# Normalised rows transposed by DMA instead of TensorE, PSUM banks shared out anew, and the stages' orders changed

### What does this kernel compute?

```python
x = x + 0.5 * ffn(layernorm(x)); x = x + attn(layernorm(x)); x = x + 0.5 * ffn(layernorm(x))

def ffn(xf):                                    # d_ff = 16 groups of 64
    logits = einsum('bl,lxy->bxy', xf @ m1, m2) + mb
    pick = argmax(logits, -1)                   # one of the 64 columns of each group
    mid = relu(einsum('ai,aji->aj', xf, w1 columns picked))
    return einsum('aj,aji->ai', mid, w2 rows picked) + b2

def attn(x):                                    # 4 heads of 64, 64 slots
    q, k, v = silu(x @ Wq), silu(x @ Wk), x @ Wv
    f = log_sigmoid(x @ Wf) / 8;  s = 1 - exp(f)
    # for each time step: hk = hk*exp(f) + k s^T;  p = softmax(q*scale @ hk)
    #                     hv = exp(f)*hv + s v^T;  o = p @ hv
    return (rmsnorm(o) * g).reshape(b, t, 256) @ Wo
```

### What was edited?

In both feed-forward stages the four transposes on TensorE and the ScalarE copy out of PSUM are replaced by one DMA transpose of the tile's 128 x 512 float16 rows, issued from ScalarE's queue. PSUM that this frees is given to a second mid buffer in the fused stage. There q/k and v/f, which had a bank each, share one; v/f is computed first, and the low-rank product and the mask logits lie between the two. The orders of TensorE, ScalarE and VectorE in the fused stage are changed. In attention the logits and the read-out, which shared a bank, get banks of their own: the logits with the two columns of the decay, the read-out with its transposed output. There transposes of k and S come ahead of the logits, the state update behind the products, and the mask and the ScalarE copies earlier.

```diff
 
@@ -59,7 +60,8 @@
 def after_ring_dma(eng, sems, tile, lag=0):
 
     if tile.has(lag):
-        eng.wait_ge(sems[tile.ring], tile.seq * 16 + 16 * (1 - lag // 4))
+        back, ring = divmod(tile.ring - lag, 4)
+        eng.wait_ge(sems[ring], tile.quarter * 16 + 16 * (1 + back))
 
 
...
 
@@ -410,19 +412,17 @@
                                                self.xn_hl[:, t.slot, 0], ALU.mult,
                                                ALU.subtract).then_inc(self.low_made, 1)
 
-            def transpose(self, pe, t, xT_ps):
-                after(pe, self.low_made, t)
-                after(pe, self.xT_made, t, lag=1)
-                for part in range(2):
-                    for k in range(KD):
-                        at = (part * KD + k) * P
-                        last = nc.tensor.transpose(xT_ps[:, at:at + P],
-                                                   self.xn_hl[:, t.slot, part, k * P:(k + 1) * P], ident16[:, :])
-                last.then_inc(self.xT_done, 1)
-            def evacuate(self, act, t, xT_ps):
-                after(act, self.xT_done, t)
-                nc.scalar.activation(self.xT_hl[:, t.ring], xT_ps, ACT.Copy).then_inc(self.xT_made, 1)
+            def ready_to_turn(self, act, t, read):
+                after(act, self.low_made, t)
+                after(act, read, t, lag=4)
+            def turn(self, act, t):
+                act.dma_start_transpose(self.xT_hl[:, t.ring].rearrange("p n k t -> p (n k) t"),
+                                        self.xn_hl[:, t.slot].rearrange("p n d -> p (n d)")
+                                        ).then_inc(self.xT_turned[t.ring], 16)
 
         def three(dst, left, right, blocks):
...
 
@@ -439,25 +439,22 @@
             dst_t = dst.rearrange("(t p) d -> t p d", p=P)
             UNROLL, LONGEST_LAG = 8, 4
             D = d_model
-            MIDS = 1 if projected is not None else 2
             scope = ExitStack()
 
             def fb(name, shape, dt=f32):
                 return scope.enter_context(nc.sbuf_tensor(f"{name}_{base}", shape, dt))
 
             logits_ps = psum(scope, f"logits_ps_{base}", 2 * BANK)
-            mid_ps = [psum(scope, f"mid_ps{s}_{base}", 2 * BANK) for s in range(MIDS)]
-            front_ps = psum(scope, f"front_ps_{base}", BANK)
-            res_ps = psum(scope, f"res_ps_{base}", BANK)
-            xT_ps = front_ps[:, 0:BANK // 2].bitcast(f16)
-            low_ps = front_ps[:, BANK // 2:BANK // 2 + P]
+            mid_ps = [psum(scope, f"mid_ps{s}_{base}", 2 * BANK) for s in range(2)]
+            res_bank = psum(scope, f"res_bank_{base}", BANK)
+            res_ps = res_bank[:, 0:D]
             PER_BANK = BANK // P
-            x1T_ps = res_ps[:, BANK // 2:BANK].bitcast(f16)
             xT_hl = norm.xT_hl
-            if projected is not None:
-                qk_ps = psum(scope, "qk_ps", BANK)
-                vf_ps = psum(scope, "vf_ps", BANK)
+            if projected is None:
+                low_ps = psum(scope, f"low_ps_{base}", BANK)[:, 0:P]
+            else:
+                low_ps = res_bank[:, D:D + P]
+                qkvf_ps = psum(scope, "qkvf_ps", BANK)
                 qkvf_out = scope.enter_context(nc.sbuf_tensor("qkvf_out", [P, 2, 4, D], f32))
                 qk_projected, vf_projected = sem("qk_projected"), sem("vf_projected")
...
                     stages = [(lambda t: norm.load(sp, t, src_t), 6), (load_residual, 0), (store, -2)]
@@ -512,7 +510,7 @@
                         after(act, mid_picked, t)
 
                         after(act, res_done, t, lag=2)
-                        nc.scalar.activation(midT_hl[:, t.slot, 0], mid_ps[t.slot % MIDS][:, :], ACT.Relu
+                        nc.scalar.activation(midT_hl[:, t.slot, 0], mid_ps[t.slot][:, :], ACT.Relu
                                              ).then_inc(mid_high_made, 1)
 
...
                     def low_high(t):
@@ -522,34 +520,27 @@
                         nc.scalar.activation(low_h1[0:d_low, t.slot], low_ps[0:d_low, :],
                                              ACT.Copy).then_inc(low_h1_made, 1)
 
-                    def evacuate_xT(t):
-                        after(act, mid_picked, t, lag=4)
-                        norm.evacuate(act, t, xT_ps)
-                    def evacuate_x1T(t):
-                        after(act, vf_projected, t, lag=4)
-                        norm2.evacuate(act, t, x1T_ps)
                     def swish(t):
                         after(act, qk_projected, t)
-                        after_dma(act, qkvf_stored, t, lag=2)
-                        nc.scalar.activation(qkvf_out[:, t.slot, 0:2], qk_ps[:, :].rearrange("p (n d) -> p n d", n=2),
+                        nc.scalar.activation(qkvf_out[:, t.slot, 0:2], qkvf_ps[:, :].rearrange("p (n d) -> p n d", n=2),
                                              ACT.Silu, scale=1.0 / S_ATT).then_inc(swish_made, 1)
 
                     def scale_vf(t):
                         after(act, vf_projected, t)
-                        nc.scalar.activation(qkvf_out[:, t.slot, 2:4], vf_ps[:, :].rearrange("p (n d) -> p n d", n=2),
+                        after_dma(act, qkvf_stored, t, lag=2)
+                        nc.scalar.activation(qkvf_out[:, t.slot, 2:4], qkvf_ps[:, :].rearrange("p (n d) -> p n d", n=2),
                                              ACT.Copy, scale=1.0 / S_ATT).then_inc(vf_scaled, 1)
 
                     high = (lambda t: norm.high(act, t), 4)
+                    ready = (lambda t: norm.ready_to_turn(act, t, mid_picked), 3)
+                    turn = (lambda t: norm.turn(act, t), 3)
                     if projected is not None:
                         nc.scalar.preload_act_table_set("silu_and_others")
-                        stages = [high, (lambda t: norm2.high(act, t), -3), (low_high, 2), (mid_high, 0),
-                                  (evacuate_xT, 3), (evacuate_x1T, -4), (swish, -5), (scale_vf, -5)]
+                        stages = [high, (lambda t: norm2.ready_to_turn(act, t, qk_projected), -4),
+                                  (lambda t: norm2.high(act, t), -3), (lambda t: norm2.turn(act, t), -4),
+                                  ready, (mid_high, 0), (scale_vf, -5), (low_high, 2), turn, (swish, -5)]
                     else:
-                        stages = [high, (low_high, 2), (mid_high, 0), (evacuate_xT, 3)]
+                        stages = [high, (low_high, 2), ready, (mid_high, 0), turn]
                     pipeline(act, stages, tiles, base, UNROLL, LONGEST_LAG)
 
...
 
@@ -596,18 +587,25 @@
                         if projected is not None:
                             after(dve, norm2.centred, t, lag=2)
                         nc.vector.scalar_tensor_tensor(x_out[:, t.slot],
-                                                       res_ps[:, 0:d_model], FFN_SCALE,
+                                                       res_ps, FFN_SCALE,
                                                        x_res[:, t.slot], ALU.mult, ALU.add).then_inc(out_made, 1)
+                    def low_of_x1(t):
+                        after(dve, norm.stats_made, t, lag=-8)
+                        after(dve, norm2.stats_made, t, lag=-1)
+                        norm2.low(dve, t)
 
                     stages = [(finish, -2), (lambda t: norm.stats(dve, t), 5), (low_low, 2), (first_max, 1),
                               (reached, 1), (lambda t: norm.aggregate(dve, t), 5),
                               (lambda t: norm.low(dve, t), 4), (reject, 1), (mid_low, 0)]
                     if projected is not None:
-                        stages = [(finish, -2), (lambda t: norm.stats(dve, t), 5), (low_low, 2),
-                                  (lambda t: norm2.stats(dve, t, out_made), -2), (first_max, 1), (reached, 1),
+                        stages = [(finish, -2), (lambda t: norm.stats(dve, t), 5),
+                                  (lambda t: norm2.stats(dve, t, out_made), -2),
+                                  (low_of_x1, -3),
                                   (lambda t: norm.aggregate(dve, t), 5), (lambda t: norm2.aggregate(dve, t), -2),
-                                  (lambda t: norm2.low(dve, t), -3), (lambda t: norm.low(dve, t), 4),
-                                  (reject, 1), (mid_low, 0)]
+                                  (lambda t: norm.low(dve, t), 4), (mid_low, 0), (low_low, 2), (first_max, 1),
+                                  (reached, 1), (reject, 1)]
                     pipeline(dve, stages, tiles, base, UNROLL, LONGEST_LAG)
 
...
 
@@ -659,45 +659,35 @@
                         after(pe, mid_low_made, t)
                         after(pe, out_made, t, lag=1)
                         if projected is not None:
-                            after(pe, norm2.xT_made, t, lag=3)
-                        three(res_ps[:, 0:d_model],
+                            after(pe, low_h1_made, t, lag=-3)
+                            after(pe, low_low_made, t, lag=-3)
+                        three(res_ps,
```

(91 more changed lines are left out.)

### Where does the old version spend its time?

How to read it: one execution, slowest core, us unless ns; L and a number is a source line. 1 busy time by engine, 2 the same in 40 slices (tenths; PEclk the granted TensorE clock), 3 DMA queues, 4 the chain that set the end, 5 groups by cost and what they waited for, 6 DMA issues and landing times. The chain is left out here.

```text
span 3369.1 us, 100843 instructions
## 1 busy us (share of the span) xinstructions
PE 3148.2 (93%) x36736; PEld 2741.3 (81%) x36736; DVE 2652.0 (79%) x4369; ACT 1655.2 (49%) x4554; POOL 1367.5 (41%) x2170
## 2 busy tenths in 40 slices
PE   4999999999999999889999999999799999999999
PEld 4888888888888888688877878887688888888888
DVE  6777777776776777478778788878699999999998
ACT  3444444444444444477777777777533333333332
POOL 3443443334433444255555555555433333333332
PEclk9999999999999999899999999999899999999999
DMA  3222222222222222323333333333211111111111
GB/s 80 91 91 89 88 83 86 89 89 83 86 87 89 88 83 93 110 90 102 103 103 102 97 101 101 103 103 103 68 52 57 56 53 54 56 56 53 55 56 47
DMA packets 206666, 275.93 MB, mean 82 GB/s; under 512 B 23412, under 2 KB 173300, under 8 KB 206456
## 3 DMA queue, kind: packets, MB, share of 16 engines
q1 hardware_dynamic: 206456, 272.73, 24.8%
HBM read 155.19 MB, written 117.44 MB: 81 GB/s over the span
## 5 line engine op out<-in xcount | busy, mean ns | idle before, releaser
L635 PE MATMUL mid_ps<-ffn_xT_hl,w_hl 128*128 128x128 f16 x12288 | 754.1, 223 | 27.3 <-issue 23.8
L635 PEld LDWEIGHTS mid_ps<-ffn_xT_hl,w_hl 128*128 128x128 f16 x12288 | 722.2, 100 | 30.5 <-issue 26.0
L432 PE MATMUL res_ps<-w_hl,midT_hl 128*128 128x256 f16 x6144 | 712.6, 273 | 2.3 <-ACT att_xT_hl L425 1.7
L432 PEld LDWEIGHTS res_ps<-w_hl,midT_hl 128*128 128x128 f16 x6144 | 595.6, 98 | 95.7 <-issue 1.9
L388 POOL TENSOR_TENSOR ffn_var_eps<-ffn_moments,eps_col 128x1 f32<-128x1 f32 x256 | 94.1, 368 | 1368.1 <-DVE ffn_moments L384 1368.1
L515 ACT ACTIVATE midT_hl<-mid_ps 128x1024 f16<-128x1024 f32 x256 | 261.9, 1023 | 740.7 <-PE mid_ps L646 740.7
L562 DVE TENSOR_TENSOR_SCAN runmax<-restart,logits_ps 128x1024 f32<-128x1024 f32 x256 | 585.4, 2287 | 8.1 <-PE logits_ps L624 0.2
L583 DVE SCALAR_TENSOR_TENSOR midT_hl<-mid_ps,midT_hl 128x1024 f16<-128x1024 f32 x256 | 312.1, 1219 | 31.3 <-ACT midT_hl L515 31.3
L567 DVE TENSOR_TENSOR step<-runmax 128x1024 bf16<-128x1024 f32 x256 | 314.6, 1229 | 8.9
L598 DVE SCALAR_TENSOR_TENSOR x_out<-res_ps,x_res 128x256 f32<-128x256 f32 x256 | 107.6, 420 | 223.9 <-PE res_ps L432 223.8
L393 POOL TENSOR_TENSOR ffn_rstd<-ffn_var_eps,minus_half 128x1 f32<-128x1 f32 x256 | 270.5, 1057 | 24.6 <-POOL ffn_var_eps L388 8.9
(11 more groups left out here) (150 smaller groups left out, 6707.7 us busy)
## 6 DMA issues: line engine op xcount, KB each, us to landing
projected<-qkvf_out SPq DMA_DIRECT2D x128, 512.0 KB, 2.7
qkv<-projected SPq DMA_DIRECT2D x128, 384.0 KB, 3.3
x<-x_out SPq DMA_DIRECT2D x256, 128.0 KB, 1.8
x_res<-x SPq DMA_DIRECT2D x256, 128.0 KB, 2.1
x_in<-in_L_attn_x SPq DMA_DIRECT2D x128, 128.0 KB, 2.1
x_res<-in_L_attn_x SPq DMA_DIRECT2D x128, 128.0 KB, 2.1
gate<-projected SPq DMA_DIRECT2D x128, 128.0 KB, 3.1
x_in<-x SPq DMA_DIRECT2D x128, 128.0 KB, 2.0
```

Of the source, the lines that this page charges most:

```text
L432: last = nc.tensor.matmul(dst, left(lp, k), right(rp, k), start=(k == 0 and lp == rp), stop=(k == blocks - 1 and lp == 1))
L635: nc.tensor.matmul(mid_ps[t.slot % MIDS][:, cols], w1_hl[:, wp, k, cols], xT_hl[:, t.ring, xp, k], start=(c % PER_BANK == 0 and k == 0 and ...
```

### What were the times without the change?

| | |
|---|---|
| median of 3 runs | 3368.12 us (3366.62 to 3370.56) |
| profiled execution, its time / its span | 3370.86 us / 3369.1 us |
| busy share of the span: TensorE, its weight load, VectorE, ScalarE, GpSimd | 93%, 81%, 79%, 49%, 41% |
| TensorE busy in 500 to 1000 us (fused stage) | 476.44 us, granted clock 0.97 |
| TensorE busy in 1560 to 2000 us (attention) | 398.26 us, granted clock 1.00 |
| TensorE busy in 2480 to 2900 us (last stage) | 420.00 us, granted clock 1.00; VectorE 392.04 us |
| a 128 KB store of a tile's output, from issue to landing, median | 1.8 us |

### What was expected?

The prediction took TensorE to bound both feed-forward stages. Its terms, -48 us in the fused stage, -8 us in the last stage and -16 us in attention, sum to -72 us, or 3296 us, range 3235 to 3400.

### Faster or slower?

The edit saved 2.9% of the run time.

The changed kernel takes 3268.86 us (3267.67 to 3270.51, 4 runs) against 3367.94 us for the kernel before: 99 us less, a ratio of 0.9705 with a 95% interval of 0.9688 to 0.9722.

A forecast was written before the change was run, and what follows sets the result against it.

The forecast's parts named there:

- The fused stage, forecast -48 us: Fused stage: eight transposes off TensorE save 0.45 us a tile, 58 us over 128 tiles, less 10 us for new waits.
- 10 us for new waits: Fused stage: 10 us given back, as v/f and q/k share a bank and DMA transposes must land within a tile's period.
- the second mid buffer is worth little: Fused stage: two mid buffers buy little, as TensorE hardly waits there; no size given.
- The last stage, forecast -8 us: Last stage: four transposes off TensorE save 28 us over 128 tiles; late DMA transposes lose 20 us.
- a DMA transpose needs 3 to 4 us: Last stage: guessed landing time against some 3.1 to 3.3 us available, so about half a stall, 20 us lost.
- The route to slower: Last stage: transpose needs 4.5 us, low-rank products wait 1.2 us, 154 us lost against 92 saved, 3430 us; slower 0.22.
- Attention, forecast -16 us: Attention: separate banks and the earlier transposes and mask save 16 us of TensorE's waits for "issue" and the mask.
- a third of 70 us: Attention: share of TensorE's waits taken over the stage, from 33.9 us "issue" and 15.6 us mask in 760 of 1,070 us.

### Why the forecast came near, and which two of its three terms were wrong

The forecast was 3296 us, 72 us less than before; the change brought 99 us.

**Main cause.** TensorE bounds both feed-forward stages, and the change takes eight transposes a tile from it in the fused stage and four in the last. With only attention restored to its old form the kernel took 3304.23 us, so 64 us of the gain are the feed-forward stages'. The other 35 us are attention's: that the logits and the read-out no longer share a PSUM bank brings 84 us there (3304.23 to 3220.11 us), and the new orders of the engines take 49 us back (3220.11 to 3268.86 us).

**The fused stage, forecast -48 us, held at -41 us.** The forecast took 0.45 us a tile over 128 tiles for the eight transposes, 58 us, and gave back 10 us for new waits, for one because the v/f and q/k products now share a bank. Timeline of the kernel before, one tile's up product, the transposes of both norms, and the next tile's up product:

```profile
1002.95 2.84 PE L635 MATMUL mid_ps<-ffn_xT_hl,w_hl 128*128 128x128 f16 x48
...
1006.08 0.39 PE L419 MATMUL front_ps<-ident,ffn_xn_hl 128*128 128x128 f16 x4
1006.30 0.39 PE L419 MATMUL res_ps<-ident,att_xn_hl 128*128 128x128 f16 x4
...
1012.97 0.22 PE L635 MATMUL mid_ps<-ffn_xT_hl,w_hl 128*128 128x128 f16 x1
```

The up products start 10.02 us apart there and 9.56 us apart after the change: 0.46 us a tile. From the stage's first up product to its last pick product it took 1340.2 us before and 1292.2 us after: 48 us. The drain behind it, in which the last tiles' projections are finished before attention's first transposes, grew by 6.6 us, which leaves 41. TensorE's waits for the shared bank and for its transposed rows come to 7.5 us, and all of them lie in this drain; in the loop before it TensorE is never shown waiting for the shared bank. That TensorE's time is what counts was tested: eight transposes of no use put back on it cost 65.5 us. That the second mid buffer is worth little was a step too: with one buffer the kernel took 3274.83 us, so it brings 6 us at most, which is within what the stage varies by between kernels that leave it alone.

**The last stage, forecast -8 us, was mis-sized at -24 us.** The step that failed is the guess that a DMA transpose needs 3 to 4 us from issue to landing and so eats 20 of the 28 us. It takes 2.5 us, and some 3.1 us are there: the issue begins at 2803.47 us and the first reader at 2806.60 us. All waits of TensorE for it in the stage come to 4.3 us, 4 times, all before 2500 us, and 28 less 4.3 is the 24 us. Going back to TensorE's transposes in this stage alone cost 27.9 us, 23.6 of them in the stage. The route to slower, a transpose of 4.5 us with 1.2 us of waiting a tile, did not come: the transpose takes 0.7 us more than the plain 128 KB store of 1.8 us that the guess set out from, not the 1.2 to 2.2 us more that I had put on top. (This stage's own plain store takes 2.1 us.)

**Attention, forecast -16 us, was mis-sized at -35 to -39 us, and its two parts go opposite ways.** The forecast took a share of the waits for the mask and for "issue", without saying what the latter was. It called this a third of 70 us, which would be 23 us and not 16, and it took the stage for 1,070 us where it is 982. But the step that failed is to size the gain as a part of these waits: splitting the bank alone was worth 84 us, more than all 70. The forecast did not ask what the shared bank costs. The Trainium skill's page "PSUM — Partial Sum Buffer", section "PSUM bank collisions raise a hardware error", says that TensorE and another engine must not access the same bank in the same 32 partitions at once; by that rule, a program must make TensorE wait while VectorE reads the bank, and the trace of the kernel before agrees with such a wait. Timeline of that kernel in attention:

```profile
1802.96 0.39 PE L1215 MATMUL bank_ends<-ident,Pt 128*128 128x128 f32 x2
1803.16 0.42 DVE L1050 TENSOR_TENSOR o_raw<-bank_rows,inv_total 128x256 f32<-128x256 f32 x1 [0.44 <-PE bank_rows L1125]
...
1803.69 0.46 PE L1121 MATMUL bank_rows<-state,qkv 128*128 128x128 f32 x2 [0.34 <-issue]
```

VectorE reads the read-out out of the bank until 1803.58 us, and the logits, which write the same bank and wait for this read, start at 1803.69 us. That is 0.73 us after the transposes of Pt ahead of them, which cost 0.22 us where nothing waits behind them (1799.90 to 1800.12 us in the changed kernel). It is so in every tile: in all 103 between 1500 and 2300 us the logits start some 0.1 us or less after VectorE's read ends. The profile calls the wait "issue", 33.9 us in 760 us of the stage, and I read over what it is. The mean distance from the start of one group to that of the next, per tile, taken from TensorE's timelines between 1500 and 2300 us, sizes it:

| from the start of ... to what follows it on TensorE | before | split banks, old orders | as changed |
|---|---|---|---|
| the transposes of Pt | 0.83 us | 0.32 us | 0.48 us |
| the read-out | 1.23 us | 1.23 us | 1.55 us |
| a whole tile (from Pt to Pt) | 7.78 us | 7.05 us | 7.47 us |

The split bank alone takes 0.51 us a tile out of the first line, 65 us over 128 tiles. As a whole kernel, split banks with the old orders took 3220.11 us, 84 us less than the same kernel with one bank. The new orders are the change's loss: they cost 49 us with two banks (3268.86), though they gain 15 us with one bank (3304.23 to 3288.84). That attention's term, and with it the sum, came as near as it did is in part luck: with the bank's gain alone the kernel would have been 76 us below the forecast, outside its range.

Where the 49 us sit is shown by the table: 0.32 us a tile ahead of the transposes of Pt and 0.16 us ahead of the transposes of k and S, 61 us over 128 tiles; elsewhere in the tile the new orders give some back, so that the stage is 48.6 us longer (943.7 against 895.1 us). In the new orders both follow work at the end of VectorE's step. Timeline of the kernel after:

```profile
1806.65 0.39 DVE L1060 SCALAR_TENSOR_TENSOR x_out<-bank_ends,x_res 128x256 f32<-128x256 f32 x1
...
1806.96 0.83 DVE L964 SCALAR_TENSOR_TENSOR St<-keep,expnG 128x256 f32<-128x256 f32 x1
...
1807.18 0.41 PE L1208 MATMUL bank_ends<-ident,Pt 128*128 128x128 f32 x2 [0.23 <-DVE x_out L1060]
...
1807.89 0.41 PE L1079 MATMUL bank_T<-ident,qkv 128*128 128x128 f32 x2 [0.30 <-issue]
```

The transposes of Pt start when x_out is done (1807.04 us), and those of k and S when S is done (1807.79 us); three of four tiles look like this. Since the logits come behind the latter, and VectorE's next step needs the logits, this reads as one loop through both engines. I argued that opening it on TensorE's side would give the 49 us back, and that failed: with TensorE's order alone put back the kernel took 3406.47 us; in its trace ScalarE, under its new order, waits 1.39 us in a tile for transposes made late. With VectorE's alone it took 3372.12 us, with ScalarE's alone 3267.60 us. In the two slow ones TensorE's granted clock in the stage was 0.97 and not 1.00, which by my estimate is some 30 us of each (3% of the 1076 and 1039 us that the stage took in them). That the loop is the reason for the 49 us is therefore argued, not shown. TensorE's and ScalarE's old orders together, with VectorE's new one, were not tried, nor TensorE's and VectorE's old ones with ScalarE's new one.

### What carries over to other kernels?

Where TensorE is at its limit, price what is taken off it by the distance between starts of its groups, and ask of the DMA that replaces it only whether it lands before its first reader; here 2.5 us stood against 3.1. A wait called "issue" in front of a write to a shared PSUM bank deserves a look at who reads that bank last: giving the logits and the read-out a bank each was worth 84 us here under the old orders. Stage orders of several engines are one decision: measure a reordering by itself, apart from other changes, and with all its engines together. Two of the three mixed sets tried here were 103 and 138 us slower than the new set, and what gained 15 us on one set of banks lost 49 us on another.

### What did the runs show of the hardware?

- A DMA transpose of 128 x 512 float16 values within SBUF took 2.5 us (median of 256) from issue to landing on ScalarE's queue; its issue took 1.21 us, where a plain DMA's on SyncE's queue beside it took 0.33 to 0.39 us.
- The issue did not hold up ScalarE's work that stood ahead of it: the ReLU started at 2803.45 us and took its usual 1.02 us, and the issue ran from 2803.47 us. Nothing stood close behind it there (ScalarE's next work starts at 2806.61 us), so what it does to later work is not shown.
- The 384 transposes made 208,896 packets (544 each) and 50.38 MB, and took 8.0% of the DMA engines' span. The median store of the tile's output stayed at 1.8 us in the first two stages and at 2.1 us in the last.
- The Trainium skill's page "DMA: Bandwidth & Descriptors", section "DMA Transpose (X-bar)", names 2-byte types and the queues of SyncE and ScalarE for a plain DMA transpose. This kernel's are float16, all on ScalarE's queue, so the trace agrees as far as it goes; no run here tried another queue or type.
